# Moving the expert weight loads of a routed feed-forward from ScalarE's queue to SP's

## The chip, the cores and the metric
The kernel runs on one core of one Trainium2 chip. The metric is device time in microseconds of one launch, lower is better. A core has TensorE (PE), VectorE (DVE), ScalarE (ACT), GpSimd (POOL) and SyncE (SP); each runs its own list of instructions in order, and semaphores order them against each other. DMAs are issued from such a list (here SP, ACT and POOL issue them) and run on the core's 16 DMA engines.

## The reference
The input x has 128 x 64 tokens of width 128 (8192 tokens). Four layers follow one another, each with two gated residual steps:

```
x = x + tanh(g_xattn[i]) * cross_attention_i(layernorm(x), ctx)
x = x + tanh(g_ffn[i])   * feed_forward_i(layernorm(x))
```

The attentions have 16 heads of width 8. The feed-forwards differ. Layer 1 is a mixture over all 8 experts, layer 2 a matrix product on fp8-rounded values. Layers 0 and 3, which matter here, are mixtures of 8 experts with top-2 routing. The reference computes them over all experts with a weight that is zero for all but two:

```
# layer 0: probs -> top_k(2) -> comb[token, expert], then for each expert e
out += comb[:, e, None] * (silu(gate) * up) @ down_w[e].T      # gate, up = split(normed @ gate_up_w[e].T), 384 each
# layer 3: cw from the two largest router probabilities, then for each expert e
output += cw[:, e:e+1] * (new_gelu(x @ w1[e].T + b1[e]) @ w2[e].T + b2[e])    # hidden width 512
```

Layer 0 has a shared expert besides. All of it is in float32.

## The kernel before, in words
The kernel works through eight phases with a barrier of all engines between them. Attention and the dense feed-forwards go over the tokens in 16 chunks of 512. For layers 0 and 3 the feed-forward has three parts. `dispatch` normalises, routes, and writes every token's row twice into a DRAM buffer `xg`, sorted by expert, with scatters issued by POOL. `block_table` makes a table of NB = 72 blocks of SLOT = 256 rows: for each block j the first row in `xg` and the row of its expert's weights. `experts` then computes the blocks and writes results into `yg`, again with scatters by POOL (two for a block, L602).

`experts` has a loop over the 72 blocks on each engine. The program text of each engine is its order; there is no scheduler. The names:

- SP, `rows_in(j)` (L386 to L392): reads the table entry (`value_load`, L391) and loads the rows of block j, 132 KB, into `xin`, one of WBUF = 3 buffers. It waits until the rows of block j-3 were transposed by PE (`t_ps`) and used by VectorE (`row`).
- ACT, `weights_in(j)` (L848 to L855): reads the other table entry and loads the expert's weights, 576 or 578 KB, into `wg` (a part of `w_ffn`), again three buffers. It waits for `dn_ps`, which says that `down(j-3)` is done, and in layer 3 for `b_ok` too, since the bias of the second product lies in the same buffer. Three loads are issued ahead of the loop, then `weights_in(j + 2)` stands behind block j's activation.
- PE, for each j: `turn_x(j + 1)` transposes the rows of the next block into psX (L1165), `up(j)` multiplies by the first weights (L1177 to L1180 in layer 0, L1187 in layer 3; it waits for the weights, `wl`), `down(j - 1)` multiplies by the second ones (L1200).
- ACT besides: `turned(j + 1)` copies psX to `xgT` (L843, L846), then the activation of block j (L869, L879).
- DVE: in layer 0 `gate(j)` multiplies gate and up; `result(j - 1)` applies the routing weight to psY (L1668; in layer 3 first the bias, L1671, which raises `b_ok`, then the weight, L1674, which raises `y_ok`); `rows(j + 1)` works out scatter indices from `xin` (L1654 to L1659), raising `row`.
- POOL: after `y_ok` of block j, the two scatters into `yg`.

So a buffer of weights is free when `down` of its block is done (and, in layer 3, the bias is read). SP before the loop issues eight pads into `xg` and waits for these and all scatters of `dispatch`; ACT waits for the table alone.

Of the kernel before, what the change touches and what calls it, by code (L numbers as in the profile page):

```python
# [16 lines left out]
P = 128  # L17
# [12 lines left out]
E = 8  # L30
# [21 lines left out]
NB = 2 * TOK // SLOT + E  # L52
# [4 lines left out]
WROW = {0: 1152, 3: 1156}  # L57
MSTEPS = {0: 31, 3: 32}
WBUF = 3


def program(nc, a, out):
# [4 lines left out]
    with ExitStack() as ctx:  # L67
        def sb(name, shape, dt=F32):
            return ctx.enter_context(nc.sbuf_tensor(name, shape, dt))
# [24 lines left out]
        wg = w_ffn[:, 0:WBUF * 1156].rearrange("p (b n) -> p b n", b=WBUF)  # L94
# [70 lines left out]
        table = sb("table", [1, NB, 2], I32)  # L165
# [95 lines left out]
        def _(sp):  # L261
# [115 lines left out]
            def experts(lay):  # L377
                m = MO[lay]
                sp.wait_ge(m["tab"], 1)
                for x in range(E):  # L380
                    row = sp.value_load(padrow[0:1, x:x + 1], min_val=0, max_val=XROWS - SLOT)
                    sp.dma_start(xg[bass.ds(row, SLOT), :], a["pads"][x * SLOT:(x + 1) * SLOT, :]).then_inc(pad_done, 16)
                sp.wait_ge(pad_done, 16 * E * (1 + lay // 3))
                sp.wait_ge(m["sc_done"], 16 * 2 * TILES)

                def rows_in(j):  # L386
                    b = j % WBUF
                    if j >= WBUF:
                        sp.wait_ge(m["t_ps"], j - WBUF + 1)
                        sp.wait_ge(m["row"], 4 * (j - WBUF + 1))  # L390
                    row = sp.value_load(table[0:1, j, 0:1], min_val=0, max_val=XROWS - SLOT)  # L391
                    sp.dma_start(xin[:, b, :, :], xg[bass.ds(row, SLOT), :].rearrange("(t p) d -> p t d", p=P))                        .then_inc(m[f"xl{b}"], 16)  # L392

                for j in range(NB):
                    rows_in(j)

            def results_in():
                m = MO[3]
# [7 lines left out]
            barrier(sp, 0)  # L406
            barrier(sp, 1)
            experts(0)
            barrier(sp, 2)
            attention(1)  # L410
# [6 lines left out]
            barrier(sp, 7)  # L417
            barrier(sp, 8)
            experts(3)
            barrier(sp, 9)  # L420
            results_in()
# [213 lines left out]
        def _(act):  # L635
            e = act
# [197 lines left out]
            def experts(lay):  # L834

                m, n = MO[lay], HB[lay]

                def turned(j):
                    e.wait_ge(m["t_ps"], j + 1)
                    if j >= 2:  # L840
                        e.wait_ge(m["up_ps"], (j - 1) if lay == 0 else 2 * (j - 1))
                    if lay == 0:
                        e.activation(xgT[:, j % 2, :], psX[:, 0:SLOT], ACT.Identity, bias=vec[:, 7:8], scale=vec[:, 6:7])\  # L843
                            .then_inc(m["t_sb"], 1)
                    else:
                        e.activation(xgT[:, j % 2, :], psX[:, 0:SLOT], ACT.Copy).then_inc(m["t_sb"], 1)  # L846

                def weights_in(j):  # L848
                    b = j % WBUF
                    if j >= WBUF:  # L850
                        e.wait_ge(m["dn_ps"], j - WBUF + 1)
                        if lay == 3:
                            e.wait_ge(m["b_ok"], j - WBUF + 1)
                    row = e.value_load(table[0:1, j, 1:2], min_val=0, max_val=(E - 1) * P)
                    e.dma_start(wg[:, b, 0:WROW[lay]], a[f"wmoe{lay}"][bass.ds(row, P), :]).then_inc(m[f"wl{b}"], 16)  # L855

                e.wait_ge(m["tab"], 1)
                for j in range(WBUF):
                    weights_in(j)
                turned(0)  # L860
                for j in range(NB):
                    if j + 1 < NB:
                        turned(j + 1)
                    b = j % 2
                    if lay == 0:
                        e.wait_ge(m["up_ps"], j + 1)
                        if j >= 2:
                            e.wait_ge(m["h_ok"], j - 1)
                        e.activation(msg[:, b, :], psB[b][0][:, 0:n * SLOT], ACT.Silu).then_inc(m["act_ok"], 1)  # L869
                        if 1 <= j < NB - 2:  # L870
                            weights_in(j + 2)
                    else:
                        e.wait_ge(m["wl%d" % (j % WBUF)], 16 * (j // WBUF + 1))
                        if j >= 2:
                            e.wait_ge(m["dn_ps"], j - 1)
                        for k in range(n):
                            if k % 2 == 0:
                                e.wait_ge(m["up_ps"], 2 * j + k // 2 + 1)
                            act = e.activation(mh[:, b, k * SLOT:(k + 1) * SLOT], psB[b][0][:, k * SLOT:(k + 1) * SLOT],  # L879
                                               ACT.Gelu_apprx_tanh, bias=wg[:, j % WBUF, 1024 + k:1025 + k])  # L880
                        act.then_inc(m["act_ok"], 1)
                        if 1 <= j < NB - 2:
                            weights_in(j + 2)

            e.wait_ge(setup, 1)
            e.mul(vec[:, 8:9], vec[:, 0:1], ATTN_SCALE).then_inc(setup, 1)
# [4 lines left out]
            dispatch(0)  # L891
            barrier(e, 1)
            experts(0)
            barrier(e, 2)
            attention(1)
# [8 lines left out]
            dispatch(3)  # L904
            barrier(e, 8)
            experts(3)
            barrier(e, 9)
            out_t = out.rearrange("(t p) d -> p t d", p=P)
# [993 lines left out]
```

## Time and profile before
| | |
|---|---|
| time, median of 3 runs | 3345.41 us (3345.02 to 3350.53) |
| the profiled execution: its time, its span | 3345.41 us, 3343.6 us |
| busy share of the span: PE, DVE, ACT, POOL | 75%, 47%, 41%, 29% |
| queue q1 (SP): moved, share of 16 engines | 90.25 MB, 10.6% |
| queue q10 (ACT): moved, share of 16 engines | 90.37 MB, 8.6% |
| mean granted clock of TensorE | 0.88 |

The span is from the first to the last instruction of the profiled execution. Shares are averages over phases with different limits. The two `experts` phases lie at about 703 to 1043 us and 2953 to 3302 us. A line number is that of the kernel before. PEld is PE's weight load, which overlaps its products. An entry "idle ... <-X" or "waited for" gives the time an engine stood still before an instruction, and what ended that time.

### The profile page before, as it was taken

The numbers are of one execution on the slowest core, as the hardware profiler recorded it, in microseconds if no ns is written. First come the engines' busy times: TensorE is split into PE (matmuls) and PEld (weight loads), VectorE is DVE, ScalarE is ACT, GpSimd is POOL, SyncE is SP. The second block draws the span as 40 slices with busy tenths as digits, with TensorE's granted clock in tenths as the row PEclk, the third lists the DMA queues.
The fourth block names the chain that finished last, engine by engine and source line by source line (L and its number), as shares of the span: only waits on it lengthen the run. The fifth ranks groups of instructions, "written<-read, shape, count | busy, mean of one in ns | idle before, by whom it ended". The sixth has DMA issues, their size and how long they took to land. (4 is left out here: it accounts for less than half of the span.)

```text
span 3343.6 us, 75538 instructions
## 1 busy us (share of the span) xinstructions
PE 2517.0 (75%) x28328; PEld 1799.6 (54%) x28328; DVE 1554.9 (47%) x4219; ACT 1381.0 (41%) x1967; POOL 974.2 (29%) x1036
## 2 busy tenths in 40 slices
PE   5888855539997899899999789982499952249883
PEld 2555533338885555577777545651255531138773
DVE  3555544424443677511121167767567753413332
ACT  2555532213332566544444356650266620024441
POOL 4454436634442121100000000001111126634444
PEclk9999976669997999899999899995599975579997
DMA  3101101136663221000000011110011101146666
GB/s 97 23 22 22 23 21 39 39 110 196 196 193 117 73 61 52 22 0 0 0 0 0 16 39 45 40 40 0 23 29 29 28 26 39 39 128 197 189 192 217
DMA packets 143747, 219.13 MB, mean 66 GB/s; under 512 B 27177, under 2 KB 94513, under 8 KB 143026
## 3 DMA queue, kind: packets, MB, share of 16 engines
q1 hardware_dynamic: 96930, 90.25, 10.6%
q10 hardware_dynamic: 29232, 90.37, 8.6%
q0 software_dynamic: 17408, 36.21, 3.1%
q8 instruction: 104, 1.70, 0.2%
q14 instruction: 73, 0.60, 0.1%
HBM read 157.48 MB, written 43.61 MB: 60 GB/s over the span
## 5 line engine op out<-in xcount | busy, mean ns | idle before, releaser
L1363 DVE TENSOR_REDUCE mx<-psS 128x16 f32<-128x1024 f32 x264 | 322.8, 1223 | 308.1 <-PE psS L986 306.8
L602 POOL DMA_INDIRECT yg<-ysb,yidx x288 | 280.3, 973 | 412.9 <-DVE ysb L1668 180.0
L459 POOL TENSOR_TENSOR ve<-mv,eps 128x4 f32<-128x4 f32 x102 | 20.6, 202 | 1188.1 <-DVE mv L1339 1186.0
L710 ACT ACTIVATE work<-psT 128x1024 f32<-128x1024 f32 x260 | 266.4, 1025 | 196.9 <-PE psT L995 196.1
L704 ACT ACTIVATE work<-work 128x1024 f32<-128x1024 f32 x264 | 278.5, 1055 | 148.7 <-DVE work L1365 145.0
L1365 DVE TENSOR_TENSOR work<-psS,mx 128x1024 f32<-128x1024 f32 x264 | 323.2, 1224 | 9.1
L995 PEld LDWEIGHTS psT<-ident,work 128*128 128x128 f32 x2080 | 234.9, 143 | 153.8 <-issue 90.1
L986 PE MATMUL psS<-kexp,qT 64*64 64x512 f32 x2112 | 292.1, 624 | 31.0 <-DMA kexp<-kT 19.0
L566 POOL DMA_INDIRECT xg<-gio,posi x256 | 252.1, 985 | 187.2 <-DVE gio L1536 108.1
L995 PE MATMUL psT<-ident,work 128*128 128x128 f32 x2080 | 281.8, 279 | 2.3 <-ACT work L710 1.5
L1200 PEld LDWEIGHTS psY<-w_ffn,work 128*128 128x128 f32 x2016 | 247.6, 192 | 9.3 <-DVE work L1645 1.2
L1200 PE MATMUL psY<-w_ffn,work 128*128 128x128 f32 x2016 | 248.4, 275 | 1.6 <-DVE ysb L1668 1.0
L1099 PE MATMUL psX<-ident,gio 128*128 128x128 f32 x128 | 35.6, 434 | 188.1 <-DVE gio L1482 175.5
L1009 PE MATMUL psO<-work,v 128*32 128x64 f32 x8192 | 167.6, 222 | 4.0 <-issue 2.9
L1015 PE MATMUL psY<-work,ones 128*32 128x128 f32 x4096 | 159.0, 273 | 0.0
L1253 PEld LDWEIGHTS psO<-w_ffn,work 128*128 128x128 f32 x1024 | 131.3, 192 | 50.7 <-issue 49.7
L1253 PEld LDWEIGHTS psY<-w_ffn,work 128*128 128x128 f32 x1024 | 131.3, 192 | 50.7 <-issue 49.7
L935 PE MATMUL psX<-ident,xn 128*128 128x128 f32 x408 | 77.7, 321 | 107.4 <-DVE xn L1350 107.4
L1009 PEld LDWEIGHTS psO<-work,v 128*32 128x32 f32 x8192 | 126.5, 109 | 49.2 <-issue 38.4
L1350 DVE TENSOR_SCALAR xn<-x_sb,mv,rstd 128x128 f32 (+1 forms) x408 | 117.7, 351 | 66.5 <-POOL rstd L461 60.9
L935 PEld LDWEIGHTS psX<-ident,xn 128*128 128x128 f32 x408 | 51.8, 161 | 166.4 <-DVE xn L1350 89.3
L779 ACT ACTIVATE work<-psT,b 128x512 f32<-128x512 f32 x128 | 88.0, 687 | 118.8 <-PE psT L1240 118.7
(230 smaller groups left out, 4576.9 us busy)
## 6 DMA issues: line engine op xcount, KB each, us to landing
w_ffn<-in_wmoe ACTq DMA_DIRECT2D x72, 578.0 KB
w_ffn<-in_wmoe ACTq DMA_DIRECT2D x72, 576.0 KB
ctxT<-in_ctxT SPq DMA_DIRECT2D x76, 256.0 KB, 2.7
xin<-xg SPq DMA_DIRECT2D x144, 132.0 KB
kexp<-kT SPq DMA_DIRECT2D x1152, 16.0 KB
gio<-yg SPq DMA_DIRECT2D x16, 512.0 KB, 3.9
work<-yg SPq DMA_DIRECT2D x16, 512.0 KB, 6.4
yg<-ysb,yidx POOLq DMA_INDIRECT x288
```

The source lines that it names most:

```text
L566: e.indirect_dma_start(out=xg, out_offset=bass.IndirectOffsetOnAxis(ap=posi[:, g, c, t:t + 1], axis=0), in_=gio[:, g % 2, t, :], in_offset ...
L602: e.indirect_dma_start(out=yg, out_offset=bass.IndirectOffsetOnAxis(ap=yidx[:, b, t:t + 1], axis=0), in_=ysb[:, b, t, :], in_offset=None, ...
L704: e.activation(sc[:, s % 2], sc[:, s % 2], ACT.Exp).then_inc(p_ok, 1)
L710: e.activation(pT[:, s % 2, :], psT[:, :], ACT.Copy).then_inc(pt_ok, 1)
L986: m = e.matmul(psS[64 * half:64 * half + 64, 512 * k:512 * k + 512], qT[64 * k:64 * k + 64, b, c:c + SEQ], kexp[64 * k:64 * k + 64, b, :, ...
L995: m = e.transpose(psT[:, r * P:(r + 1) * P], sc[:, s % 2, 2 * r:2 * r + 2, :].rearrange("p a b -> p (a b)"), ident[:, :])
L1009: e.matmul(psO[32 * c:32 * c + 32, s * P + 64 * half:s * P + 64 * half + 64], v2[:, b, 2 * s + half, 64 * c + 16 * hi:64 * c + 16 * hi + 3 ...
L1015: m = e.matmul(psY[32 * c:32 * c + 32, s * P:(s + 1) * P], ones2[:, hi, :], pT[:, s % 2, at:at + P], start=(hi == 0), stop=(hi == 1))
L1200: mm = e.matmul(psY[:, t * D:(t + 1) * D], mh[:, b, k * SLOT + t * P:k * SLOT + (t + 1) * P], w[:, d0 + k * D:d0 + (k + 1) * D], start=(k ...
L1253: m = e.matmul(y[:, t * D:(t + 1) * D], hbuf[:, n % 4, t * P:(t + 1) * P], w_ffn[:, 2048 + hb * D:2048 + (hb + 1) * D], start=False, stop= ...
L1363: e.tensor_reduce(mx[:, :], src, AX, ALU.max).then_inc(s_max, 1)
L1365: e.tensor_tensor(sc[:, s % 2], src, over_keys(mx[:, :]), ALU.subtract).then_inc(s_sub, 1)
```

## The change
The weight loads are taken out of ACT's list and put into SP's, with the same table read and the same wait on `dn_ps`. In layer 3 the second wait is on `y_ok` in place of `b_ok`. SP's list, which held the row loads alone, now has rows and weights in turn: three of each ahead of the loop, then `rows_in(j + 3)` and `weights_in(j + 3)`.

```diff
@@ experts of SP
+                def weights_in(j):
+                    b = j % WBUF
+                    if j >= WBUF:
+                        sp.wait_ge(m["dn_ps"], j - WBUF + 1)
+                        if lay == 3:
+                            sp.wait_ge(m["y_ok"], j - WBUF + 1)
+                    row = sp.value_load(table[0:1, j, 1:2], min_val=0, max_val=(E - 1) * P)
+                    sp.dma_start(wg[:, b, 0:WROW[lay]], a[f"wmoe{lay}"][bass.ds(row, P), :]).then_inc(m[f"wl{b}"], 16)
+
+                for j in range(WBUF):
+                    rows_in(j)
+                    weights_in(j)
                 for j in range(NB):
-                    rows_in(j)
+                    if j + WBUF < NB:
+                        rows_in(j + WBUF)
+                    if j + WBUF < NB:
+                        weights_in(j + WBUF)
@@ experts of ACT
-                def weights_in(j):
-                    b = j % WBUF
-                    if j >= WBUF:
-                        e.wait_ge(m["dn_ps"], j - WBUF + 1)
-                        if lay == 3:
-                            e.wait_ge(m["b_ok"], j - WBUF + 1)
-                    row = e.value_load(table[0:1, j, 1:2], min_val=0, max_val=(E - 1) * P)
-                    e.dma_start(wg[:, b, 0:WROW[lay]], a[f"wmoe{lay}"][bass.ds(row, P), :]).then_inc(m[f"wl{b}"], 16)
-
-                e.wait_ge(m["tab"], 1)
-                for j in range(WBUF):
-                    weights_in(j)
                 turned(0)
...
-                        if 1 <= j < NB - 2:
-                            weights_in(j + 2)
...
-                        if 1 <= j < NB - 2:
-                            weights_in(j + 2)
```

ACT's list at the start of layer 0's loop, before: `table` is the block table, `w_ffn<-in_wmoe` a weight load, `xgT` the copy of the transposed rows, `work<-psS` or `psT` the activation of a block.

```order
L855 DMA w_ffn<-in_wmoe 128x1152
L843 ACTIVATE xgT<-psX,vec 128x256 [waits m_t_ps0] x2
L869 ACT_TABLE_LOAD
L869 ACTIVATE work<-psS 128x768 [waits m_up_ps0]
L843 ACTIVATE xgT<-psX,vec 128x256 [waits m_up_ps0,m_t_ps0]
L869 ACTIVATE work<-psT 128x768 [waits m_up_ps0]
L854 TENSOR_LOAD table [waits m_dn_ps0]
L854 ISA x2
L855 ISA
L855 DMA w_ffn<-in_wmoe 128x1152
L843 ACTIVATE xgT<-psX,vec 128x256 [waits m_up_ps0,m_t_ps0]
```

In the changed kernel only the `xgT` and `work` instructions are left there. SP's list in the loop of layer 0, before: each row load waits for `row` and `t_ps` of three blocks earlier.

```order
L391 TENSOR_LOAD table [waits m_row0,m_t_ps0]
L391 ISA x2
L392 ISA
L392 DMA xin<-xg 128x2x132
L391 TENSOR_LOAD table [waits m_row0,m_t_ps0]
L391 ISA x2
L392 ISA
L392 DMA xin<-xg 128x2x132
```

The same place in the changed kernel: rows of a block, its weights, rows of the next block.

```order
L391 TENSOR_LOAD table [waits m_row0,m_t_ps0]
L391 ISA x2
L392 ISA
L392 DMA xin<-xg 128x2x132
L400 TENSOR_LOAD table [waits m_dn_ps0]
L400 ISA x2
L401 ISA
L401 DMA w_ffn<-in_wmoe 128x1152
L391 TENSOR_LOAD table [waits m_row0,m_t_ps0]
L391 ISA x2
L392 ISA
L392 DMA xin<-xg 128x2x132
```

What moved: the weight load now stands between two row loads in one list, and the second row load is reached once `down` of three blocks before the weights' block is done.

## Rows read from the trace of the kernel before

**Rows 1.** The page, slices: mean busy tenths of the DMA engines, 40 slices
```profile
DMA  3101101136663221000000011110011101146666
```

**Rows 2.** Stretches of both expert loops: us, busy by engine, clock, DMA share, GB/s
```profile
728.68:1025.92 297.24, 287.94 (x1743) 258.34 (x1742) 127.69 (x470) 92.16 (x134) 130.37 (x134) 1.00 0.64 194
2979.44:3284.51 305.07, 269.63 (x1770) 241.49 (x1769) 94.86 (x409) 130.01 (x340) 132.38 (x136) 1.00 0.63 192
```

**Rows 3.** Line L855 in layer 0's and layer 3's stretch: count, ns, first and last
```profile
L855 ACTq DMA_DIRECT2D w_ffn<-in_wmoe x68: 344/345/345, 728.7 to 1025.9; - x68
...
L855 ACTq DMA_DIRECT2D w_ffn<-in_wmoe x69: 344/345/349, 2979.4 to 3284.5; - x69
```

**Rows 4.** Waits in layer 3's stretch: us in total, times, longest
```profile
PEld psT L1187 <- DMA w_ffn<-in_wmoe: 35.1, 33, 2.0
```

**Rows 5.** Waits in layer 0's stretch
```profile
PEld psS L1177 <- DMA w_ffn<-in_wmoe: 10.8, 22, 1.6
...
PE psX L1165 <- DMA xin<-xg: 0.4, 1, 0.4
```

**Rows 6.** Chain of waits, layer 3: start us, us, what
```profile
3036.98 3.44 DMA w_ffn<-in_wmoe
...
3094.25 3.87 DMA w_ffn<-in_wmoe
...
3098.16 1.99 PE psT L1187 x8
3100.16 1.80 PE psY L1200 x16
...
3101.98 0.44 DVE ysb L1671
...
3103.16 3.75 DMA w_ffn<-in_wmoe
```

**Rows 7.** Timeline, layer 0: start us, us, instruction, [idle before <-releaser]
```profile
727.82 0.38 PE L1165 MATMUL psX<-ident,xin 128*128 128x128 f32 x2
...
731.97 0.38 PE L1165 MATMUL psX<-ident,xin 128*128 128x128 f32 x2
...
732.83 0.34 ACTq L855 DMA_DIRECT2D w_ffn<-in_wmoe  x1
...
736.75 1.16 PEld L1177 LDWEIGHTS psS<-xgT,w_ffn 128*128 128x128 f32 x6 [0.17 <-DMA w_ffn<-in_wmoe]
...
741.70 0.34 ACTq L855 DMA_DIRECT2D w_ffn<-in_wmoe  x1
```

**Rows 8.** Timeline, layer 3
```profile
3003.46 4.40 SPq L392 DMA_DIRECT2D xin<-xg  x2
3004.44 0.25 PEld L1165 LDWEIGHTS psX<-ident,xin 128*128 128x128 f32 x2
...
3005.21 0.42 DVE L1674 TENSOR_TENSOR ysb<-ysb,ygate 128x256 f32<-128x256 f32 x1
3005.94 0.35 ACTq L855 DMA_DIRECT2D w_ffn<-in_wmoe  x1
```

**Rows 9.** DMA: slices of 3007.5 to 3011; queues in layer 0's stretch (packets, MB, share)
```profile
DMA  8866959594959799699989881432222100000000
...
q10 hardware_dynamic: 9648, 39.52, 41.8%
q1 hardware_dynamic: 18271, 9.08, 13.0%
```

**Rows 10.** Timeline, start of layer 0's loop
```profile
715.60 4.19 SPq L392 DMA_DIRECT2D xin<-xg  x4
717.97 0.16 DVE L1654 TENSOR_TENSOR yflag<-xin,eb 128x2 f32<-128x2 f32 x1 [34.74 <-DMA xin<-xg]
...
719.87 2.66 PE L1177 MATMUL psS<-xgT,w_ffn 128*128 128x256 f32 x6
```

**Rows 11.** An attention stretch of layer 1, columns as in rows 2
```profile
1045.00:1300.00 255.00, 215.97 (x3653) 132.32 (x3657) 163.11 (x282) 144.93 (x179) 47.21 (x51) 0.92 0.24 66
```

## The prediction
> **What bounds the kernel now.** I read the slices first: the DMA line is at 6 in two stretches only, the two expert stages (`experts(0)` and `experts(3)`), and nothing outside them is touched by the change [rows 1]. So each stage is read by itself. The table by stretches has PE busy for 288 of 297 us in the first and 270 of 305 us in the second, at full clock, with the DMA engines 64% and 63% busy [rows 2]: that looks like a PE bound. It isn't quite, and the next views say why. Counting weight loads gives the period of a block: 67 intervals in 297.24 us, 4.44 us a block, in layer 0; 68 intervals in 305.07 us, 4.49 us, in layer 3 [rows 3]. The waits then name what is late: PE's weight loads wait on the arrival of `w_ffn` (35.1 us on one of its two accumulators in layer 3, 10.8 us in layer 0), and next to nothing on the rows `xin` (0.4 us, once) [rows 4, 5].
>
> The chain shows the loop behind these waits [rows 6]. A weight load is issued (3094.25) and lands after 3.87 us; `up` of that block runs 1.99 us; `down` of the block before it 1.80 us; that frees the third buffer; VectorE adds the bias (0.44 us); the next load is issued at 3103.16. This is 8.91 us, and it spans two blocks, because `down(j-1)` comes after `up(j)`: 4.46 a block, against a measured 4.49. In layer 0 the same loop is seen in the timeline: issued 732.83, `up` starts on its landing 736.75, next issue 741.70, that is 8.87 us for two blocks, and twice the period is 8.87 [rows 7]. PE alone could do a layer 0 block in 4.15 us (from one transpose at 727.82 to the next at 731.97, no wait between) [rows 7]. So the path of both stages is load latency plus one `up` plus one `down`, and PE has little slack beside it. ScalarE and VectorE are not on it but for the bias add and the issue. What is added between "buffer free" and "PE may start `up`" is paid once in two blocks.
>
> **The change part by part.**
> *The issue moves from ScalarE's queue to SP's.* The condition is the same, `down` of three blocks before. ScalarE was idle at the wait: the issue follows the end of the bias add (3101.98 + 0.44) by 0.74 us, and that is the read of the table and the issue itself [rows 6]. SP has to do these same instructions, so I take 0. Between 0 and 0.3 us a loop is possible if SP reads slower. ScalarE is freed of 138 waits and issues; `xgT` and the activations come earlier, but PE waits on neither, so the gain is 0.
>
> *Layer 3 waits for `y_ok` in place of `b_ok`.* It is one VectorE operation later, 0.42 us (3005.21), and I allow 0.04 us between the two [rows 8]. It lies on the loop: 0.46 us for two blocks. Queued behind this wait on SP is the next row load.
>
> *The row load moves behind the weights.* This is the large term. Before, SP had only rows to load, and `rows_in` ran three blocks ahead: held only by VectorE's `rows`, it issued one at 3003.46 and the second 4 us later, near 3007.5, which is 1.5 us after the weights of 3005.94 [rows 8]. The rows issued with the weights of block J were those of block J+2. Now SP's order is `rows_in(J), weights_in(J), rows_in(J+1), weights_in(J+1)`, so `rows_in(J+1)` waits behind `weights_in(J)`, which waits on `down(J-3)`. PE's order is `turn_x(J+1), up(J), down(J-1)`: it turns the rows of block J+1 *before* it multiplies block J. Hence `up(J)` can start only when weights J and rows J+1 have both landed, and the rows are issued last. The distance of the row load shrinks by a block, and its landing becomes the end of the wait.
>
> How late is it? The rows' issue follows the weights' by one table read and issue, some 1.0 us (0.74 and the issue's 0.35). They are also behind them at the DMA engines. A weight load takes 41.8% of 297.24 us / 67 = 1.85 us of all 16 engines, a row load 13.0%, that is 0.58 us [rows 9]. Without any queueing the rows would come 1.0 us after the issue of the weights plus their own landing, about 2.4 us when the queue is empty (715.60 to the flag at 717.97) [rows 10]: 3.4 us, before the weights. With both in one queue in order they come at the weights' 3.87 plus 0.58, 4.45 us. The trace has a measured case of both together: for the weights of 3005.94 and rows of about 3007.5, the slices of 3007.50 to 3011 show the engines at work until the 32nd of 40, that is 3010.3, 4.4 us after the weights' issue, although the rows were issued 0.5 us later than they now would be [rows 9]. I take 4.48, so 0.6 us later than 3.87. The bounds: 0 (no queueing) and 1.2 (the 0.58 twice, and a straggling engine). The Trainium skill, DMA: Bandwidth & Descriptors, section Queues, rings and completion order, says that each of SP and ACT owns one ring on each of the 16 engines, that descriptors are consumed in ring order, and that between rings an engine takes turns; by it the rows must follow the weights' last descriptors on every engine, where before they took turns with them. The trace agrees as far as it goes: in the busy stretch above, rows and weights overlapped on separate queues. The same page, section Issuing engines are not separate DMA queues, holds that the issuing engine saves sequencer time only; by that alone the move would cost nothing, and the sum would be the two small terms.
>
> After the rows land, PE must still turn them: 0.25 us of weight loads (L1165) before `up` can start [rows 8]. Before, this was done inside the wait for the weights. So + 0.25 a loop, bounded by 0 and by 0.38, the transposes' whole length [rows 7].
>
> *The start of each stage.* Before, the first three weight loads were issued beside the pads, before SP's waits on the pads and the scatters; now they stand in SP's program behind these waits and between the row loads. Rows 0 leave at 715.60 as before, weights 0 at about 716.65, landing 720.5, rows 1 at 721.1 by the 0.6 above, `up(0)` after a transpose at 721.5, where it was 719.87 [rows 10]: + 1.6 us. Layer 3 has the same program: 3.5 us for both, within 2 and 6. The pads lose a competitor, but their issue by SP sets their pace: 0.
>
> *Sum.* 69 of the 72 loads of a stage are issued inside the loop, 34.5 loops. Layer 0: 34.5 x (0.6 + 0.25) = 29.3 us. Layer 3: 34.5 x (0.6 + 0.25 + 0.46) = 45.2 us. Start 3.5. Together 78 us. The profiled execution took 3345.4 us, around its span of 3343.6, and that is the median as well: 3345 + 78 = 3423 us. With the bounds of rows 0.3 to 1.2 us late, it is 34.5 x (0.55 + 1.01) + 2 = 56 and 34.5 x (1.45 + 1.91) + 6 = 122: 3401 to 3467.
>
> **Rivals.**
> *The rows are hidden anyway* (no queueing behind the weights, landing at 3.4 us). For it: 3.4 is worked out from a measured landing, and the engines are only 64% busy. Against it: the busy stretch of rows 9, whose digits stay mostly at 8 and 9 up to the 24th slice, while weights, rows and scatters are in it together. It leaves the `y_ok` term, 34.5 x 0.46 = 16, and 3.5: 3365 us.
>
> *The weights gain more than the rows lose* (faster). Before, the tail of a weight load shared the engines with the rows. If rows no longer cut in and still arrive in time, the weights land like the fastest of the chain, 3.44 and not 3.87 us [rows 6]. Layer 0: 34.5 x 0.43 = 15 us less; layer 3: 0.43 less and 0.46 more, nothing; start 3.5 more. 3334 us. It decides if the rows land within 3.2 us of the weights' issue, 0.25 before the weights, which asks that they overtake them. Against it is the distance in issue.
>
> *The clock falls too.* PE would idle some 1 us in every block pair more than now. In 1045 to 1300 us PE was busy 216 of 255 us and was granted 0.92 [rows 11]; both stages now have 1.00 with 97% and 88% [rows 2], and would fall to about 85% and 78%. The PE part of the loops is some 138 x 4.1 = 566 us; 8% of it is 45 us: 3468 us. Against it: the second stage held 1.00 at 88%.
>
> *A small or no effect*, another resource being the bound so that nothing of this counts: 3345. The loops fit the periods to 1%, so this is unlikely.
>
> **How the numbers follow.** Forecast 0.70 (3423, its own range 3401 to 3467); rows hidden 0.12 (3365); clock or a longer queue 0.10 (3468 and over); faster 0.04 (3334); no effect 0.04. A difference of 0.2%, 6.7 us, is about what a measurement can tell. Slower by more than that 0.92, within it 0.04, faster 0.04. The range leaves out "faster", "no effect", part of "rows hidden" and the far end: 3370 to 3472.
>
> **What would show it.** In the profile after: SP's queue holds all 144 weight loads; the period of a block rises to about 4.9 us in layer 0 and 5.15 in layer 3. The waits of PE's transpose (L1165 there moved by one line) on `xin` rise from 0.4 us to tens of us, and the waits of `up` on `w_ffn` all but vanish, for the transpose in front of them has waited already. The chain reads: VectorE `ysb` twice in layer 3, SP, then `xin` from `xg`, transpose, `up`, `down`. If the chain still has `w_ffn` in front of `up` and no wait on `xin`, the rows step is wrong and the time is near 3365; a granted clock under 1.00 in the stages shows the third rival; a period of layer 3 that grows no more than layer 0's shows the `y_ok` step wrong.

## The result: 3.1% slower, 100 us

The changed kernel took 3445.92 us in the median of 4 runs (3441.18 to 3453.77), the kernel before 3345.22 us beside it. The ratio is 1.031, with a 95% interval of 1.029 to 1.0331. The prediction was 3423 us with a range of 3370 to 3472: the time lies in the range, 23 us above the forecast. Every ratio here compares launches in the chip's usual, fast state; one launch of e9 below, 3721.70 us, was in a slower one and is left out of its ratio. Where gains and losses below are given in microseconds, they are a difference of ratios times 3345 us, unless the text says that they are medians; by its ratio the change costs 104 us, by the medians 101.

First the table of stretches for the changed kernel, from the first weight load inside the loop to the last one, layer 0 then layer 3 (us, busy time of PE, PEld, DVE, ACT, POOL, granted clock, DMA share, GB/s). They answer to [rows 2], and the two lines after them, the weight loads by line with count, duration in ns, first and last start, to [rows 3].

```profile
730.42:1069.07 338.65, 294.34 (x1766) 263.25 (x1765) 126.73 (x475) 93.25 (x136) 132.36 (x136) 0.99 0.55 173
3020.95:3383.55 362.60, 276.08 (x1770) 248.96 (x1769) 93.91 (x408) 136.70 (x341) 132.34 (x136) 0.97 0.54 162
...
L401 SPq DMA_DIRECT2D w_ffn<-in_wmoe x69: 332/333/342, 730.4 to 1069.1; - x69
L401 SPq DMA_DIRECT2D w_ffn<-in_wmoe x69: 332/333/342, 3020.9 to 3383.6; - x69
```

The same 68 intervals took 305.07 us in layer 3 before [rows 3] and take 362.60 now: 5.33 us a block against 4.49, 57.5 us more. In layer 0 they take 338.65 us, 4.98 a block against 4.44, so 68 x 0.54 = 37 us more. Together this is 94 of the 98.4 us by which the span grew (3343.6 to 3442.0). In layer 3 the same 1770 products kept PE busy for 276.08 us, 6.45 more than before: the rest of its 57.5 us is waiting. The DMA share fell from 0.64 and 0.63 to 0.55 and 0.54, and in the slices of the page the two stages, at 6 before [rows 1], are mostly at 5, and longer; the queues' totals show that all of the weights now go through q1, SP's (packets, MB, share), which had 90.25 MB before:

```profile
DMA  3100101145553222000000011110111101155556
...
q1 hardware_dynamic: 117666, 175.34, 18.2%
...
q10 hardware_dynamic: 8496, 5.28, 0.5%
```

Who waits is in the waits of the changed kernel, layer 0 (738 to 1069 us), then layer 3 (3020.9 to 3384); total us, times, longest.

```profile
PEld psX L1164 <- DMA xin<-xg: 51.8, 47, 2.5
PE psX L1164 <- DMA xin<-xg: 42.5, 40, 2.3
...
PEld psX L1164 <- DMA xin<-xg: 97.5, 58, 3.3
PE psX L1164 <- DMA xin<-xg: 86.5, 58, 3.1
```

In neither stretch is there a wait of `up` on `w_ffn` any more, where there were 35.1 and 10.8 us [rows 4, 5]. The waits on rows, 0.4 us before [rows 5], took their place, in front of the transpose. The chain of waits in layer 3 shows one loop of two blocks (start us, us, what), one of the shortest, and answers to [rows 6]:

```profile
3098.62 0.44 DVE ysb L1670
3099.08 0.43 DVE ysb L1673
...
3099.58 0.27 SPq L400
...
3100.30 0.33 SPq L401
...
3100.74 0.26 SPq L391
...
3101.45 3.04 DMA xin<-xg
...
3104.53 0.44 PE psX L1164 x2
3104.97 1.73 PE psS L1186 x8
3106.70 1.80 PE psY L1199 x16
...
3108.52 0.44 DVE ysb L1670
```

Both VectorE operations stand in it, then SP's table read and the weights' issue (L401), a second table read (L391), and the rows. The rows leave 1.15 us after the weights (3101.45 against 3100.30) and land 3.04 us later, 4.19 us after the weights' issue. Then come the transpose, `up` and `down`. The loop is 9.90 us (3098.62 to 3108.52), where it was 8.91. Its 0.99 us more are, to 0.02: 0.46 for the second VectorE operation, 0.05 for SP's read and issue (0.79 from 3099.51 to 3100.30, 0.74 before), 0.32 for the landing (4.19 less 3.87), and 0.18 for the transpose, since transpose and `up` take 0.44 + 1.73 where `up` alone took 1.99. That is a clean loop, and it isn't the typical one. The time from one weight load to the second next, taken for every load of a stretch, is a loop of two blocks:

| median / mean of all loops, us | layer 0 | layer 3 |
|---|---|---|
| kernel before | 8.78 / 8.87 | 8.91 / 8.97 |
| changed kernel | 9.79 / 9.96 | 10.27 / 10.66 |

Of the 67 loops of layer 3 three are shorter than 9.90 us. What makes the typical loop longer than the one shown is the landing, here as `DMA to landing us min/median/max` of the rows in layer 0's and layer 3's stretch:

```profile
DMA to landing us min/median/max: 2.9/3.3/4.6
...
DMA to landing us min/median/max: 3.0/3.4/5.2
```

The median of 3.4 us, after an issue 1.15 us behind that of the weights, is some 4.55 us after the weights' issue, where the loop shown has 4.19.

Another part, in the long loops, is TensorE's clock. In the timeline of layer 3 (start, duration, engine, [idle before]) some loops look like this:

```profile
3246.98 0.33 SPq L401 DMA_DIRECT2D w_ffn<-in_wmoe  x1
...
3250.71 0.33 SPq L401 DMA_DIRECT2D w_ffn<-in_wmoe  x1
3251.44 0.69 PE L1164 MATMUL psX<-ident,xin 128*128 128x128 f32 x2 [2.44 <-DMA xin<-xg]
3251.87 0.38 SPq L392 DMA_DIRECT2D xin<-xg  x1
3251.93 3.16 PE L1186 MATMUL psS<-xgT,w_ffn 128*128 128x256 f32 x8
...
3256.92 1.89 PE L1186 MATMUL psT<-xgT,w_ffn 128*128 128x256 f32 x8
...
3258.58 0.33 SPq L401 DMA_DIRECT2D w_ffn<-in_wmoe  x1
```

Two weight loads come 3.73 us apart, then none for 7.87 us. PE had stood idle 2.44 us, and the eight products of `up` that follow take 3.16 us where the next eight take 1.89, because the clock was at 1.2 GHz in place of 2.4 for most of them. The stretches of 3246 to 3251, 3251 to 3255 and 3255 to 3259 us, columns as above, show its fall:

```profile
3246.00:3251.00 5.00, 3.00 (x22) 2.68 (x20) 1.50 (x7) 1.62 (x4) 2.23 (x3) 1.00 0.57 171
3251.00:3255.00 4.00, 3.56 (x11) 2.95 (x12) 0.55 (x4) 1.22 (x3) 1.67 (x2) 0.57 0.75 215
3255.00:3259.00 4.00, 4.00 (x31) 3.79 (x30) 1.31 (x6) 2.15 (x6) 0.41 (x1) 1.00 0.02 4
```

PE stood idle for over 2 us 17 times in layer 3's stretch, and 6 of these idle times were followed by a slow `up`; the longest that were not are two of 2.87 us. The granted clock was 0.97 over layer 3's stretch and 0.99 over layer 0's, against 1.00 in both [rows 2].

The start of layer 0's stage answers to [rows 10]:

```profile
712.60 0.40 SPq L392 DMA_DIRECT2D xin<-xg  x1
...
719.65 2.77 PE L1176 MATMUL psS<-xgT,w_ffn 128*128 128x256 f32 x6
...
730.42 0.34 SPq L401 DMA_DIRECT2D w_ffn<-in_wmoe  x1
```

The first `up` begins 7.05 us after the first row load, 4.27 before: 2.8 us later, where the prediction had 1.6.

### The profile page after: what moved, and what is told of

The parts are those of the page before. It is cut to its first block and busy times, and to the rows that moved or that the text cites. A ratio compares the mean times of both kernels' runs of the same rounds, so it can differ in the third digit from the quotient of the medians.

```text
span 3442.0 us, 75536 instructions
## 1 busy us (share of the span) xinstructions
PE 2534.3 (74%) x28328; PEld 1812.4 (53%) x28328; DVE 1550.9 (45%) x4219; ACT 1387.9 (40%) x1967; POOL 974.1 (28%) x1036
## 5 line engine op out<-in xcount | busy, mean ns | idle before, releaser
L985 PE MATMUL psS<-kexp,qT 64*64 64x512 f32 x2112 | 294.0, 628 | 27.2 <-DMA kexp<-kT 15.2
L1164 PE MATMUL psX<-ident,xin 128*128 128x128 f32 x288 | 63.5, 303 | 229.3 <-DMA xin<-xg 228.9
L1164 PEld LDWEIGHTS psX<-ident,xin 128*128 128x128 f32 x288 | 31.2, 145 | 251.4 <-DMA xin<-xg 157.7
```

Source lines behind the costliest of these rows:

```text
L985: m = e.matmul(psS[64 * half:64 * half + 64, 512 * k:512 * k + 512], qT[64 * k:64 * k + 64, b, c:c + SEQ], kexp[64 * k:64 * k + 64, b, :, ...
```

## The experiments

Theory A, from the prediction: the changed kernel loses because the rows of block J+1 are issued behind the weights of block J, so that the rows land last and PE must turn them first (the row term), with `y_ok` and a later start beside it. The main rival B: having weights and rows in SP's one queue costs in itself. All ratios are to the kernel before on the same chip, with a 95% interval. The medians of different rows come in part from different chips, so rows are compared by their ratios.

| kernel | median, us | ratio | interval |
|---|---|---|---|
| changed kernel | 3445.92 | 1.031 | 1.029 to 1.0331 |
| e1 rows a block ahead | 3386.32 | 1.0105 | 1.0084 to 1.0126 |
| e2 b_ok | 3427.61 | 1.0237 | 1.0212 to 1.0263 |
| e3 both | 3356.64 | 1.0033 | 1.0018 to 1.0047 |
| e4 first three weight loads on ACT | 3443.68 | 1.0276 | 1.0256 to 1.0297 |
| e5 two queues, short distance | 3411.19 | 1.0205 | 1.0183 to 1.0227 |
| e6 before with y_ok | 3365.18 | 1.006 | 1.004 to 1.008 |
| e7 SP, table read early | 3323.47 | 0.9938 | 0.9919 to 0.9957 |
| e8 before, table read early | 3316.01 | 0.9915 | 0.9896 to 0.9934 |
| e9 as e8, with y_ok | 3328.05 | 0.9947 | 0.9931 to 0.9963 |
| e10 changed, both table reads early | 3381.71 | 1.012 | 1.01 to 1.014 |
| e11 as e10, rows first | 3384.77 | 1.0129 | 1.0105 to 1.0152 |
| e12 as e3, first three on ACT | 3352.28 | 1.0035 | 1.0019 to 1.0051 |

### e1: rows a block ahead

```diff
                 for j in range(WBUF):
                     rows_in(j)
                     weights_in(j)
-                for j in range(NB):
-                    if j + WBUF < NB:
-                        rows_in(j + WBUF)
-                    if j + WBUF < NB:
-                        weights_in(j + WBUF)
+                rows_in(WBUF)
+                for j in range(WBUF, NB):
+                    if j + 1 < NB:
+                        rows_in(j + 1)
+                    weights_in(j)
```

> The changed kernel with SP's list in another order: rows_in(J+1) now stands ahead of weights_in(J), all waits as they were (y_ok in layer 3 kept). My theory (the row load issued behind the weights lands last, 4.4 us after the weights' issue, and PE turns the rows before it multiplies): the row term goes, y_ok (16 us) and the late start (some 5 us) stay: 3366 us, waits of the transpose on xin under 5 us outside the start, period 4.45 us in layer 0 and 4.7 in layer 3. Rival (weights and rows sharing SP's one queue is what costs, whatever their order): 3425 us or more.

Measured 3386 us, 20 above the forecast but 60 below the changed kernel. The order alone gives back 1.031 - 1.0105 = 2.05%, 69 us, with both kinds of load still in SP's queue. The stretches of 760 to 1020 and 3020 to 3250 us, first of the kernel before, then of e1 (columns as above), say where:

```profile
760.00:1020.00 260.00, 251.92 (x1527) 226.25 (x1526) 111.06 (x411) 81.07 (x118) 114.52 (x118) 1.00 0.64 194
3020.00:3250.00 230.00, 205.32 (x1348) 183.73 (x1348) 71.60 (x310) 98.83 (x259) 100.59 (x104) 1.00 0.64 193
```

```profile
760.00:1020.00 260.00, 250.94 (x1519) 224.93 (x1519) 111.71 (x409) 80.63 (x118) 113.41 (x117) 1.00 0.61 193
3020.00:3250.00 230.00, 184.08 (x1210) 166.29 (x1209) 64.06 (x281) 93.72 (x234) 91.25 (x94) 0.99 0.57 174
```

In layer 0 e1 runs as before (1519 products against 1527). What it lost is nearly all in layer 3 (1210 against 1348), the layer with the other wait: its 68 intervals there take 338.0 us, 4.97 us a block, where 4.7 was expected. That is where the 20 us lie.

### e2 and e3: b_ok again

```diff
                         if lay == 3:
-                            sp.wait_ge(m["y_ok"], j - WBUF + 1)
+                            sp.wait_ge(m["b_ok"], j - WBUF + 1)
```

> The changed kernel with SP's wait in layer 3 on b_ok in place of y_ok, nothing else. Theory: 0.46 us less in each of 34.5 loops, 16 us less than the changed kernel's 3446: 3430 us, layer 3's period down by 0.23 us. Rival (the wait for y_ok is hidden, since the rows are what ends last): 3446 us.

> Both edits of the two kernels before this one: rows_in(J+1) ahead of weights_in(J), and b_ok. Theory: only the start of each stage is left of the loss, 3350 us. Rival (one queue costs in itself): 3415 us or more.

e2: 1.031 to 1.0237, 24 us gained (18 by the medians), where 16 were expected. e3: 1.0033, so `b_ok` on top of e1 gains 24 us as well (30 by the medians). The intervals make each of these uncertain by some 10 us. The row term measured with `b_ok` on both sides (e2 less e3) is 2.04%, 68 us, the same as with `y_ok`: within these intervals the two terms add up. The layer 3 stretch of e3, against those just shown, is back at 1327 products:

```profile
3020.00:3250.00 230.00, 202.67 (x1327) 181.54 (x1328) 71.89 (x308) 102.63 (x256) 100.69 (x104) 1.00 0.62 192
```

Rival B is refuted as the main cause: one queue for both costs some 11 us, and that has its own question (e12).

### e4: the first three weight loads on ACT

```diff
@@ experts of SP
                 for j in range(WBUF):
                     rows_in(j)
-                    weights_in(j)
@@ experts of ACT
+                e.wait_ge(m["tab"], 1)
+                for j in range(WBUF):
+                    row = e.value_load(table[0:1, j, 1:2], min_val=0, max_val=(E - 1) * P)
+                    e.dma_start(wg[:, j, 0:WROW[lay]], a[f"wmoe{lay}"][bass.ds(row, P), :]).then_inc(m[f"wl{j}"], 16)
                 turned(0)
```

> The changed kernel, but the first three weight loads of each stage are issued by ACT as in the kernel before. Theory: only the start is mended. From the first row load's issue to the first weight load inside the loop it took 13.1 us before and 17.8 after in layer 0, so about 4 us less a stage: 3438 us. Rival (the start shifts nothing, since the loop takes over): 3446 us.

Inconclusive: 2 us by the medians, 11 by the ratios, whose intervals (1.0256 to 1.0297 and 1.029 to 1.0331) touch. In its profile the start of layer 0 did get shorter, from 17.8 to 14.3 us.

### e5: two queues, the short distance

The kernel before, with the row loads held back as far as in the changed kernel:

```diff
                         sp.wait_ge(m["row"], 4 * (j - WBUF + 1))
+                    if j > WBUF:
+                        sp.wait_ge(m["dn_ps"], j - WBUF)
+                        if lay == 3:
+                            sp.wait_ge(m["b_ok"], j - WBUF)
```

> The kernel before (weights on ACT's queue), but SP issues the rows of block J+1 only when down(J-3) is done (in layer 3 also b_ok): the distance of the row loads as in the changed kernel, on a queue of their own, and without the 1.16 us that the rows' issue follows the weights' there. Theory with both parts (issued behind, and queued behind): rows leave with the weights and land with them at 3.3 to 3.9 us, so the cost is the transpose on the path and little else, 10 to 30 us: 3365 us. Rival (the shorter distance alone is the cost, queue and issue order do not matter): 3410 us or more. Second rival (nothing of the distance shows on its own queue): 3345 us.

Measured 1.0205, 69 us slower, 46 us above what I expected: here my theory fell in one part and its rival was right. Rows and weights are on queues of their own, and nothing is issued in front of the rows. Timeline (ACT's issue), then the chain of waits of e5, layer 3:

```profile
3048.24 0.40 ACTq L859 DMA_DIRECT2D w_ffn<-in_wmoe  x1
...
3048.30 4.21 DMA xin<-xg
...
3052.67 0.44 PE psX L1169 x2
```

The rows left 0.06 us after the weights and landed 4.21 us later. The very first row load of a stage of the kernel before, alone on the engines, took 2.4 [rows 10]. In the clean loop of the changed kernel rows landed 4.19 us after the weights' issue, from the same queue and issued 1.15 us behind. Against e2, which also has `b_ok` and the short distance, e5 is 11 us faster, with intervals that overlap. So that the rows have a queue of their own matters little; what costs is that they are asked for together with the weights, and that PE needs both before `up`.

### e10 and e11: table reads ahead, and the order turned round

e10 is the changed kernel in which SP reads both table entries before the wait; e11 issues rows first besides.

```diff
-                for j in range(NB):
-                    if j + WBUF < NB:
-                        rows_in(j + WBUF)
-                    if j + WBUF < NB:
-                        weights_in(j + WBUF)
...
+                for j in range(WBUF, NB):
+                    wrow = read(j, 1)
+                    if j + 1 < NB:
+                        row = read(j + 1, 0)
+                    sp.wait_ge(m["dn_ps"], j - WBUF + 1)
+                    if lay == 3:
+                        sp.wait_ge(m["y_ok"], j - WBUF + 1)
+                    load_w(j, wrow)
+                    if j + 1 < NB:
+                        rows_free(j + 1)
+                        load_x(j + 1, row)
```

`read` is the table read, `load_w` and `load_x` the issues, `rows_free` the waits on `t_ps` and `row`. In e11 `load_w(j, wrow)` stands last.

> The changed kernel (y_ok kept, weights first, then the rows of the next block), but SP reads both table entries ahead of the wait, so weights leave 0.66 us sooner and the rows follow them after about 0.4 us in place of 1.16. Theory (rows land late because they share the engines with the weights, whenever they are issued: 4.2 us beside them on a queue of their own in e5, 4.47 behind them here): the loop gets shorter by 0.66 + 0.2 us, 34.5 x 2 x 0.86 = 59 us: 3387 us. Rival (a row load lands 3.3 us after its own issue): the loop gets shorter by 0.66 + 0.75 us, 97 us: 3349 us.

> As e10, but after the wait SP issues the rows of block J+1 first and the weights of block J second, in the same queue. Theory: rows land at 2.3 to 3 us and are out of the way, the weights leave 0.4 us later and end last, at 4.3 to 4.6 us, near what both need together in any order, and only the transpose (0.3 us) comes off the path: 3365 to 3385 us. Rival (being behind in the queue is what made the rows late, and the weights in front lose nothing): 3340 us.

e10 gained 1.9% on the changed kernel, 64 us (64 by the medians too), near the 59 of the theory and far from 97. e11 is level with e10 (1.0129 and 1.012), but not stage by stage: in equal stretches PE did 1499 products against 1465 in layer 0 and 1219 against 1249 in layer 3. Chains of waits, e10 then e11, layer 3:

```profile
3102.42 0.33 SPq L397
...
3102.99 3.43 DMA xin<-xg
...
3106.47 0.44 PE psX L1173 x2
```

```profile
3103.30 0.38 SPq L392
...
3103.88 4.23 DMA w_ffn<-in_wmoe
...
3108.15 1.99 PE psS L1195 x8
```

With weights first the pair has landed 4.00 us after its first issue (3102.42 to 3106.42). With rows first it takes 4.81 (3103.30 to 3108.11), but PE has turned the rows by then. Whatever goes first, the last of the two comes 4 us or more after the wait ends, and over the whole kernel the two orders cost the same. The order in the queue is thus not what the loss comes from, though within a stage it moves some us either way.

### e6 and e9: y_ok by itself

```diff
-                            e.wait_ge(m["b_ok"], j - WBUF + 1)     # ACT
+                            e.wait_ge(m["y_ok"], j - WBUF + 1)
```

> The kernel before with ACT's wait in layer 3 on y_ok in place of b_ok. Theory: the load latency loop is the path there, 0.46 us in each of 34.5 loops: 16 us more, 3361 us. Rival: ACT's list hides it, 3345 us.

> The kernel before with the table read ahead of the waits on ACT (as e8) and y_ok in place of b_ok. y_ok cost 20 us without the early read (e6), more than the 16 of its VectorE operation, and the weight loads of layer 3 ended some 0.2 us later after their issue than with b_ok. Theory (the extra is the scatters: POOL issues them at the same moment as the weights once both wait for y_ok): with the early read the weights leave 0.6 us ahead of the scatters again and y_ok costs its operation alone, up to 16 us: 3332 us. Rival (the extra has another cause and stays): 3337 us or more.

e6: 1.006, 20 us slower (13 to 27), around the 16 of the theory and clear of its rival. Its median loop in layer 3 is 9.44 us against 8.91, 0.53 more. e9 (on e8's table read) costs 11 us over e8, as the first theory there said it might. Whether `y_ok` costs more than its operation because the scatters leave at the same moment isn't settled: 20 and 11 us have intervals that overlap.

### e7 and e8: the table read ahead of the wait

```diff
 def weights_in(j):                                             # e8: ACT; e7: SP, with sp for e
+    row = e.value_load(table[0:1, j, 1:2], min_val=0, max_val=(E - 1) * P)
     if j >= WBUF:
         e.wait_ge(m["dn_ps"], j - WBUF + 1)
         if lay == 3:
             e.wait_ge(m["b_ok"], j - WBUF + 1)
-    row = e.value_load(table[0:1, j, 1:2], min_val=0, max_val=(E - 1) * P)
```

> Weights on SP, rows_in(J+1) ahead of weights_in(J), b_ok, the first three weight loads on ACT, and SP reads the table entry of weights_in ahead of its waits instead of behind them. Theory: the loop of load latency, up and down gets shorter by the table read, 0.6 us in two blocks, 41 us over both stages, less where PE alone needs 4.15 us a block: 3310 us. Rival (SP's read was not on the path): 3346 us.

> The kernel before with one edit: ACT reads the table entry of weights_in ahead of the waits on down and b_ok. Theory: as above, the read is done while ACT would wait: 3310 us. In layer 0 ACT's activation ends close to the end of down, so that part of the gain may be missing there: up to 3325. Rival (the read is not on the path): 3345 us.

e8 is the kernel before with this one edit. e7 has it on the kernel of e12 (below): weights on SP, rows a block ahead, `b_ok`, the first three loads on ACT. Both are faster than the kernel before: e8 by 0.85% (28 us), e7 by 0.6% (21 us). The gain of e8 is below the 35 us of its forecast and within the 3325 us that it allowed. PE's own time takes over, in layer 0 at least: the median loop there is 8.30 us, twice the 4.15 of [rows 7]. Chain of waits of e8, layer 3:

```profile
3091.38 0.44 DVE ysb L1671
...
3092.02 3.35 DMA w_ffn<-in_wmoe
...
3095.66 1.99 PE psS L1187 x8
```

From the start of the bias add to the issue it is 0.64 us here and was 1.18 [rows 6]: 0.54 us less in a loop, and the median loop of layer 3 went from 8.91 to 8.41.

### e12: what is left in e3

To e3, on SP:

```diff
-                for j in range(WBUF):
+                for j in range(WBUF + 1):
                     rows_in(j)
-                    weights_in(j)
-                rows_in(WBUF)
...
```

and on ACT the four lines of e4.

> The kernel of e3 (weights on SP, rows a block ahead, b_ok) with the first three weight loads on ACT as before. e3 was 1.0033 of the kernel before, 8 to 11 us over it. Theory (that rest is the start of each stage): the ratio falls to 1.000 to 1.001. Rival (it is the loop: rows and weights sharing SP's list and queue cost 2 to 4 us a stage even in the good order, as e7 against e8, 21 and 29 us faster, hints): the ratio stays at 1.002 or above.

The ratio is 1.0035 (1.0019 to 1.0051), as e3's 1.0033. The start is not the rest; the rival holds as far as it goes: weights on SP's list cost some 11 us (6 to 17) even in the good order, and e7 is 8 us behind e8, with intervals that overlap. The profile of e12 puts 4.6 us of this into the loops of layer 3 (309.7 us for the 68 intervals against 305.1) and 0.4 into those of layer 0 (301.9 against 301.5); where the rest lies is not shown. Whether the cause is SP's order of instructions or that both loads share a queue was not tried.

## The prediction, point by point

**What bounds the kernel**: right. The loop of load latency, `up` and `down` over two blocks carried every experiment. Shortening it by 0.54 us made the kernel 28 us faster, lengthening it by one VectorE operation 20 us slower.

**The issue on SP, taken as 0**: too small. The bound was 0.3 us a loop, which is 69 x 0.3 = 21 us; e3 and e12 leave 11 to 12 us. SP's part of the chain is only 0.05 us longer than ACT's was: 0.79 us from the end of the second VectorE operation to the issue (3099.51 to 3100.30), 0.74 before. That is some 3 us over both stages. So most of the cost lies elsewhere, and where is open.

**y_ok, 16 us**: the mechanism right, the size perhaps low: 24 us in e2 and between e1 and e3, 20 in e6, 11 between e8 and e9, each uncertain by 7 to 11 us. The typical loop got 0.50 to 0.53 us longer by it (10.27 less the 9.76 of e2; e6 against before), where 0.46 was forecast.

**The row load with the turn, 58.7 us of the sum (34.5 x 0.85, twice)**: right in kind, 69 us measured. The rows did become what ends the wait, the distance did shrink by one block, and the period in layer 0, where the wait stayed the same, shows it nearly alone. Landing 4.48 us after the weights' issue was the estimate; the clean loop has 4.19, the median of all loops 4.45 in layer 0 and 4.57 in layer 3. The part of it that failed is the reason given for it: "they are also behind them at the DMA engines", with the ring order beside it. The Trainium skill, DMA: Bandwidth & Descriptors, section Queues, rings and completion order, says that each DMA engine consumes the descriptors of a ring in order. From it the prediction drew that rows behind the weights in one ring are delayed by that. The landings don't contradict it (weights 3.9 us, rows 4.57 after the weights' issue, medians of layer 3), but the cost doesn't hang on it: on a queue of their own, issued in the same moment, the rows landed after 4.21 us (e5), and turning the order round left the time as it was (e11 against e10). The rival reading was that only the sequencer's time is at stake and the move would cost nothing. Its first half held, since one queue or two differ by 11 us with intervals that overlap (e2, e5); its conclusion fell, since e5, which keeps two queues and shortens the distance alone, loses 69 us.

**The turn, 0.25 us**: 0.18 in the clean loop.

**The start, 3.5 us**: 6.6 in the profiles (from the first row load to the first weight load inside the loop it is 13.1 us before and 17.8 after in layer 0, 13.3 and 15.2 in layer 3), but e4 and e12 don't confirm that mending it pays.

**The sum**: 78 forecast, 100 measured. The typical loop came out nearly as added up: 1.01 us longer in layer 0 (0.85 forecast) and 1.36 in layer 3 (1.31 forecast), by the medians above. Over the 34 loops of each stretch that is 81 us. The two stretches grew by 94, so some 14 us come from loops longer than the typical one, most of them in layer 3. The step that was mis-sized is the multiplication by 34.5, as if all loops were like the clean one; beside it the row term of layer 0 was 0.16 us a loop short, and the start 3 us. Landings of the rows lie between 2.9 and 5.2 us, and a late one is paid in full when nothing is loaded ahead; and after some of the longer waits the clock fell. Of the clock, a rival with 45 us, that is the small part which came true: 6.45 us of PE's busy time in layer 3. How the rest of the 14 us divides was not separated by a run. The misses but for the turn (0.18 for 0.25) point the same way, so 3423 is not near by large errors that cancel. That the reason given for the late rows failed didn't spoil it, since their landing was sized by a measured case and not by the ring order alone.

**The bounds**: the text gives 0 as the lower bound of the rows' delay and then adds up with 0.3, and the bounds of 0 to 0.3 us for SP's issue and 0 to 0.38 for the turn are in no sum. The wider range of 3370 to 3472 covers both.

**The rivals**: rows hidden, faster and no effect are refuted by the waits on `xin` and by the time. The sign named for the clock, a granted clock under 1.00, did show (0.99 and 0.97), at a seventh of the price. The forecast that layer 3 grows more than layer 0 held (57.5 and 37 us).

## What to carry to other kernels

Before putting two streams of loads in one engine's list, ask for each what it waits for and how many steps ahead it used to run, and put the one that is free sooner ahead of the one that waits. Follow the loop from "buffer free" to "buffer free" and write down every instruction on it, the reads of a table by the issuing engine too; here moving 0.5 us of such a read ahead of the wait gave 0.85%, with one line moved. Hold a loop read from a chain against the median and the mean of all of them: the one shown here was among the shortest, and a forecast made from a clean loop needs a term for the loops that are not clean.

## What the runs showed of the hardware

A 578 KB load and a 132 KB load issued within 1.2 us of each other were both there 4.0 to 4.8 us after the first issue in the loops shown, on one queue or two, in either order (4.19, 4.21, 4.00 and 4.81 us). The medians of layer 3 for the rows are 4.57 us after the weights' issue on one queue (changed kernel) and 4.28 on two (e5). The first row load of a stage, with the engines idle, took 2.4 us [rows 10], and the weights in the loop of the kernel before 3.87 [rows 6].

An idle time of PE of 2.44 us within a stage that ran at 0.97 of full clock in the mean was followed by eight products at 3.16 us in place of 1.89, with a granted clock of 0.57; two idle times of 2.87 us in the same stage were not followed by slower ones. So the length of one idle time didn't decide it.

The read of a table entry by the issuing engine stood in the loop with about half a us: the weights left 0.64 us after the start of the bias add with the read done ahead of the wait (e8), 1.18 with it behind.
